# Stores and loads of the attention stacks issued by GpSimd in place of SyncE, with the static plan made anew

**Profiler page.** One profiled execution on the slowest core, in us unless ns is written; L12 is line 12 of the kernel. 1 busy time (PEld: TensorE's weight loads), 2 busy tenths in 40 slices (PEclk: granted clock), 3 DMA queues, 4 the chain that ended last, 5 costly groups with the idle time before them and its releaser, 6 DMA issues. The chain is left out here.

```text
span 577.9 us, 15518 instructions; the slowest of 8 cores (571.5 to 577.9 us)
## 1 busy us (share of the span) xinstructions
PE 491.4 (85%) x5812; PEld 267.1 (46%) x5812; DVE 444.9 (77%) x1194; ACT 391.2 (68%) x688; POOL 184.2 (32%) x429
## 2 busy tenths in 40 slices
PE   1446888899999998999899989999999668998987
PEld 0233344353454444535345445444354444555887
DVE  6727898979987968997997898999974658973531
ACT  1221673678789687868788789777689535668873
POOL 0153331606344354443452363514227400020000
PEclk9856697999999999899999999999999986999998
DMA  7497503001340312220160052221000221100000
GB/s 174 122 217 196 139 3 89 2 2 38 103 102 2 99 44 54 86 70 1 38 188 17 3 139 56 78 58 39 2 3 1 82 61 45 28 3 3 1 6 5
DMA packets 33086, 34.68 MB, mean 60 GB/s; under 512 B 8125, under 2 KB 27366, under 8 KB 32598
## 3 DMA queue, kind: packets, MB, share of 16 engines
q1 hardware_dynamic: 33014, 33.71, 22.5%
HBM read 23.20 MB, written 10.29 MB: 58 GB/s over the span
## 5 line engine op out<-in xcount | busy, mean ns | idle before, releaser
L1367 DVE TENSOR_REDUCE top<-banks 128x1 f32<-128x512 f32 (+2 forms) x496 | 284.2, 627 | 23.2 <-PE banks L1342 15.7
L1454 ACT ACTIVATE probs<-banks 128x512 f32<-128x512 f32 (+4 forms) x403 | 249.9, 684 | 74.3 <-PE banks L1423 43.6
L1482 PE MATMUL bank_pv<-probs,values 128*18 128x256 f32 (+2 forms) x2304 | 148.8, 353 | 2.3 <-POOL probs L1461 1.9
L1461 POOL TENSOR_SCALAR_AFFINE_SELECT probs<-probs 128x512 f32<-128x512 f32 x96 | 60.8, 638 | 177.0 <-ACT probs L1454 176.8
L1335 PE MATMUL banks<-k_first,q_stack 56*128 56x512 f16 (+3 forms) x416 | 72.4, 367 | 12.2 <-DVE top L1367 6.8
L1423 PE MATMUL banks<-q_stack,k_first 58*128 58x256 f16 (+3 forms) x704 | 70.6, 277 | 11.7 <-DMA q_stack<-neg_top 5.0
L1482 PEld LDWEIGHTS bank_pv<-probs,values 128*18 128x18 f32 x2304 | 50.2, 97 | 48.2 <-issue 27.0
L1335 PEld LDWEIGHTS banks<-k_first,q_stack 56*128 56x128 f16 x416 | 19.6, 95 | 61.6 <-issue 24.9
L1423 PEld LDWEIGHTS banks<-q_stack,k_first 58*128 58x128 f16 x704 | 25.8, 95 | 47.1 <-ACT probs L1454 15.0
L1164 POOL TENSOR_TENSOR split_q<-work,split_q 128x256 f16<-128x256 f32 (+2 forms) x20 | 15.7, 784 | 68.3 <-ACT split_q L1127 68.2
L1342 PE MATMUL banks<-ident,mask_b 64*128 64x64 bf16 (+1 forms) x576 | 36.4, 204 | 0.0
(11 more groups left out here) (158 smaller groups left out, 694.8 us busy)
## 6 DMA issues: line engine op xcount, KB each, us to landing
we<-in_we SPq DMA_DIRECT2D x9, 512.0 KB, 3.6
q_scratch<-split_q SPq DMA_DIRECT2D x11, 256.0 KB, 2.7
q_stack<-q_scratch SPq DMA_DIRECT2D x12, 224.0 KB
k_scratch<-split_k SPq DMA_DIRECT2D x8, 256.0 KB, 2.8
w<-in_wd SPq DMA_DIRECT2D x8, 256.0 KB, 5.3
k_scratch<-split_k SPq DMA_DIRECT2D x16, 128.0 KB, 2.0
q_stack<-q_scratch SPq DMA_DIRECT2D x4, 448.0 KB
k_first<-k_scratch SPq DMA_DIRECT2D x6, 256.0 KB
```

The lines of the kernel that those rows point to most:

```text
L1367: nc.vector.reduce_max(dst[:, half * HM + heads[0]:half * HM + heads[0] + len(heads), qt], bank_of("max", q, i)[:, 0:len(heads) * n].rearr ...
L1454: last = nc.scalar.activation(dst, src, ACT.Exp, scale=exp_scale)
L1461: nc.gpsimd.affine_select(out=tile, in_=tile, compare_op=ALU.is_ge, fill=0.0, base=0, pattern=[[0, G], [1, P]], channel_multiplier=-1).the ...
L1482: last = nc.tensor.matmul(bank_pv[r % len(bank_pv)][32 * g:32 * g + 2 * V_COLS, first + lo:first + hi], values[:, par, x, s // 2 * G + g, ...
```

**Starting point.**

- median time: 580.39 us (578.93 to 617.37, three executions)
- profiled execution: 579.78 us, span 577.9 us
- spans of the cores: 571.5 to 577.9 us, granted clock 0.935 to 0.952
- busy: PE, DVE, ACT, POOL: 491.4, 444.9, 391.2, 184.2 us
- chain that ended last: PE 14%, DVE 4%, ACT 3%, issue 1% of the span
- DMA: 34.68 MB, all but 0.97 MB in one queue, 22.5% of 16 engines' span

**Reference program.**

```python
q = sh(xn @ Wq.T + bq); k = sh(xn @ Wk.T + bk); v = sh(xn @ Wv.T + bv)      # 16 heads of 8
rel = einsum('bhqd,ld->bhql', q + u, _pos_emb(S))
scores = (einsum('bhqd,bhkd->bhqk', q, k) + _rel_shift(rel, S, S)) * 8 ** -0.5
p = softmax(where(causal, scores, NEG))
h = h + einsum('bhqk,bhkd->bhqd', p, v) @ Wo.T + bo
h = h + gelu(_ln(h) @ W1.T + b1) @ W2.T + b2                                # four times, xn = _ln(h)
y = scale * (shared(x2) + sum_e gate_e * expert_e(x2)); out = x + y         # last, own 256 tokens
```

**Modification.** Stores (`store`) and loads (`load`) are taken out of SyncE's stream and put into GpSimd's, with the same waits, sizes and targets; the planner's stages for them move with them. All other DMAs stay on SyncE. In the planner, `lag` and `ring_time` are changed, and all constants in SOONER are new, so the order on every engine can differ. The diff, with the renaming of `sp` to `pool` inside `store` and `load` cut:

```diff
@@ SOONER (all constants replaced; those of the moved stages)
-          ("sp", "load"): -148, ("sp", "store"): 10063, ("pool", "low"): -11611, ("pool", "mask"): 3016, ("pool", "d"): -2197
+          ("pool", "load"): -2304, ("pool", "store"): 19607, ("pool", "low"): 44111, ("pool", "mask"): 21781, ("pool", "d"): -22347
...
     def lag(self, other):
         if self.name[0] in TRANSFERS:
-            return 30 if other.name[0] in TRANSFERS and other.name[0] != "load" and self.name[0] != "shift" \
-                else LANDING.get(self.name[0], 1500)
+            in_turn = other.name[0] in TRANSFERS and (self.name[0], other.name[0]) not in (("store", "load"), ("shift", "shift"))
+            return 30 if in_turn else LANDING.get(self.name[0], 1500)
...
     if name[0] in ("store", "load"):
...
-        return (slots + keys) * (1.42 if name[0] == "load" else 1.1) / (1 + (name[0] == "load" and in_haste(name[1])))
+        return (slots + keys) * (1.42 if name[0] == "load" else 1.1) \
+            * ((HH - HM if name[2] else HM) / HH if name[0] == "load" and in_haste(name[1]) else 1)
...
     if has_queries(k):
-        add("sp", ("store", k, "q"), (3 + in_haste(k)) * ISSUE, ("pool", ("low", k, "q")), (low_engine(k, "rel"), ("low", k, "rel")),
-            k and ("sp", ("store", before, "k")))
-    add("sp", ("store", k, "k"), 2 * ISSUE, (low_engine(k, "k"), ("low", k, "k")),
-        ("sp", ("store", k, "q")) if has_queries(k) else ("sp", ("store", before, "k")))
+        add("pool", ("store", k, "q"), (3 + in_haste(k)) * ISSUE, ("pool", ("low", k, "q")), (low_engine(k, "rel"), ("low", k, "rel")),
+            k and ("pool", ("store", before, "k")))
+    add("pool", ("store", k, "k"), 2 * ISSUE, (low_engine(k, "k"), ("low", k, "k")),
+        ("pool", ("store", k, "q")) if has_queries(k) else ("pool", ("store", before, "k")))
...
-        add("sp", ("load", k, half), HALVES * (1 + has_queries(k)) * 450, ("sp", ("store", k, "k")), ...
+        add("pool", ("load", k, half), HALVES * (1 + has_queries(k)) * 450, ("pool", ("store", k, "k")), ...
...
-        def load(sp, k, part):
+        def load(pool, k, part):
...
-            sp.wait_ge(split_out, STORES_TO[k])
+            pool.wait_ge(split_out, STORES_TO[k])
             if freed_by(k) is not None:
-                wait_product(sp, *last_score(freed_by(k)))
+                wait_product(pool, *last_score(freed_by(k)))
...
-            {"mask": pool_mask, "a": pool_a, "d": d_pool,
+            {"mask": pool_mask, "store": store, "load": load, "a": pool_a, "d": d_pool,
...
-             "wd": load_d_weights, "we": load_expert, "store": store, "load": load, "shift": move_shift,
+             "wd": load_d_weights, "we": load_expert, "shift": move_shift,
```

More of the change, by code:

```diff
@@ L272 @@
 SLACK = {"pe": 300, "act": 200, "dve": 300, "pool": 300, "sp": 300}
[L276 to L280, removed]
[3 rows of a table removed]
[L284 to L287, removed]
+SOONER = {("act", "a"): 1189, ("act", "b2"): -8600, ("act", "copy"): -2440, ("act", "d"): -38819,
+          ("act", "exp"): 8040, ("act", "gates"): 2251, ("act", "gelu"): -1803, ("act", "high"): -13328,
+          ("act", "score"): -1869, ("act", "up"): -6760, ("act", "x2"): -2123, ("dve", "a"): 6362,
+          ("dve", "choose"): 7252, ("dve", "d"): -3799, ("dve", "down"): 328, ("dve", "input"): -749,
+          ("dve", "logits"): -6746, ("dve", "low"): -1337, ("dve", "max"): -345, ("dve", "router"): 1279,
+          ("dve", "top"): -4009, ("dve", "x"): 1233, ("dve", "x_centre"): 4641, ("pe", "a"): 2349,
[3 rows of a table added]
+          ("pool", "a"): 457, ("pool", "d"): -22347, ("pool", "load"): -2304, ("pool", "low"): 44111,
+          ("pool", "mask"): 21781, ("pool", "store"): 19607, ("sp", "first"): 586, ("sp", "late"): 10562,
+          ("sp", "out"): -3214, ("sp", "rot"): -14495, ("sp", "shift"): -6423, ("sp", "wa"): 3632,
+          ("sp", "wd"): -2867, ("sp", "we"): -2395}
 class Stage:
@@ L371, in all_stages @@
     for name, n in ((("rot",), 1), (("wd", 0), 5), (("late",), 9), (("wa", 1), 2), (("wd", 1), 5)):
-        add("sp", name, n * ISSUE, ("sp", ("load", 0, 1)))
+        add("sp", name, n * ISSUE, ("pool", ("load", 0, 1)))
     for l in range(2, L):
@@ L444, in a_stages @@
             ("dve", ("a", k, "rel")) if what == "rel" else ("act", ("a", k, what)),
-            k and ("sp", ("store", before, "k")), k and has_queries(before) and ("sp", ("store", before, "q")))
+            k and ("pool", ("store", before, "k")), k and has_queries(before) and ("pool", ("store", before, "q")))
         add(engine, ("low", k, what), 200 + (1.9 if engine == "pool" else 1.05) * columns, ("act", ("high", k, what)))
     if has_queries(k):
-        add("sp", ("store", k, "q"), (3 + in_haste(k)) * ISSUE, ("pool", ("low", k, "q")), (low_engine(k, "rel"), ("low", k, "rel")),
-            k and ("sp", ("store", before, "k")))
-    add("sp", ("store", k, "k"), 2 * ISSUE, (low_engine(k, "k"), ("low", k, "k")),
-        ("sp", ("store", k, "q")) if has_queries(k) else ("sp", ("store", before, "k")))
+        add("pool", ("store", k, "q"), (3 + in_haste(k)) * ISSUE, ("pool", ("low", k, "q")), (low_engine(k, "rel"), ("low", k, "rel")),
+            k and ("pool", ("store", before, "k")))
+    add("pool", ("store", k, "k"), 2 * ISSUE, (low_engine(k, "k"), ("low", k, "k")),
+        ("pool", ("store", k, "q")) if has_queries(k) else ("pool", ("store", before, "k")))
     free = freed_by(k)
     for half in range(1 + in_haste(k)):
-        last = ("sp", ("load", k, 0)) if half else k and ("sp", ("load", before, int(in_haste(before))))
-        add("sp", ("load", k, half), HALVES * (1 + has_queries(k)) * 450, ("sp", ("store", k, "k")), has_queries(k) and ("sp", ("store", k, "q")), last,
+        last = ("pool", ("load", k, 0)) if half else k and ("pool", ("load", before, int(in_haste(before))))
+        add("pool", ("load", k, half), HALVES * (1 + has_queries(k)) * 450, ("pool", ("store", k, "k")), has_queries(k) and ("pool", ("store", k, "q")), last,
             free is not None and ("pe", last_score(free)))
@@ L466, in quad_stages @@
             add("pe", ("max", q, i), in_rows(len(heads) * columns) + 10 + diag * (10 + in_rows(P * len(heads))),
-                i == 0 and ("sp", load_of(k, s)), q == i == 0 and ("sp", ("table",)), last and ("pe", (*last[:2], last[2] - 1 if last[2] % 2 else last[2])),
+                i == 0 and ("pool", load_of(k, s)), q == i == 0 and ("sp", ("table",)), last and ("pe", (*last[:2], last[2] - 1 if last[2] % 2 else last[2])),
                 bank="dve", shape="rows")
@@ L476, in quad_stages @@
     else:
-        add("sp", ("shift", q), 2 * ISSUE, ("dve", ("top", q)), ("sp", ("load", 0, 1)))
+        add("sp", ("shift", q), 2 * ISSUE, ("dve", ("top", q)), ("pool", ("load", 0, 1)))
     for u in range(n_units(k)):
@@ L1164, in low, with store @@
             ops.tensor_tensor(parts[1], x, parts[0], ALU.subtract).then_inc(low_done[what], 1)
-        def store(sp, k, what):
+        def store(pool, k, what):
             if what == "k":
                 width = len(block_tiles(k)) * P
-                sp.wait_ge(low_done["k"], k + 1)
+                pool.wait_ge(low_done["k"], k + 1)
                 for i in range(2):
-                    sp.dma_start(k_scratch[k][2 * i:2 * i + 2].rearrange("r c t -> c r t"),
+                    pool.dma_start(k_scratch[k][2 * i:2 * i + 2].rearrange("r c t -> c r t"),
                                  split_k[:, i:i + 1, 0:width].broadcast_to((P, 2, width))).then_inc(split_out, 16)
@@ L1174, in store @@
             nq = query_columns(k)
-            sp.wait_ge(low_done["q"], n_query(k))
+            pool.wait_ge(low_done["q"], n_query(k))
             if in_haste(k):
                 for slot in (0, 2):
-                    sp.dma_start(q_scratch[k][slot:slot + 2].rearrange("a c t -> c a t"), split_q[:, 0, :, 0:nq])\
+                    pool.dma_start(q_scratch[k][slot:slot + 2].rearrange("a c t -> c a t"), split_q[:, 0, :, 0:nq])\
                       .then_inc(split_out, 16)
-                sp.wait_ge(low_done["rel"], n_query(k))
-                sp.dma_start(q_scratch[k][4:6].rearrange("a c t -> c a t"), split_q[:, 1, :, 0:nq]).then_inc(split_out, 16)
-                sp.dma_start(q_scratch[k][6:7].rearrange("a c t -> c a t"), split_q[:, 1, 0:1, 0:nq])\
+                pool.wait_ge(low_done["rel"], n_query(k))
+                pool.dma_start(q_scratch[k][4:6].rearrange("a c t -> c a t"), split_q[:, 1, :, 0:nq]).then_inc(split_out, 16)
+                pool.dma_start(q_scratch[k][6:7].rearrange("a c t -> c a t"), split_q[:, 1, 0:1, 0:nq])\
                   .then_inc(split_out, 16)
                 return
-            sp.wait_ge(low_done["rel"], n_query(k))
+            pool.wait_ge(low_done["rel"], n_query(k))
             parts = split_q[:, :, :, 0:nq].rearrange("p w a t -> p (w a) t")
             for slot, src in ((2, parts), (0, parts[:, 0:2, :]), (6, parts[:, 2:3, :])):
```

(12 more changed lines are left out.)

**After the run.** Change in run time: +4.6%.

| | before | after |
|---|---|---|
| median time | 579.74 us (4 executions) | 606.99 us (602.4 to 607.59, 4 executions) |
| ratio, 95% interval | | 1.0458, 1.0392 to 1.0524 |
| spans of the cores, profiled execution | 571.5 to 577.9 us | 591.3 to 605.6 us |
| PE, DVE, ACT, POOL busy | 491.4, 444.9, 391.2, 184.2 us | 498.1, 445.9, 391.8, 253.7 us |

What follows compares the result with a forecast made beforehand. The array was taken to bound the middle (PE busy 85%), with serial stretches adding straight to the end. 580.4 + 4 (start) + 2 (last projection) + 10 (middle) - 4 (shift rows) = 592, shaded to 588 us, range 568 to 610.

Steps and rivals of the forecast that it cites:

- no change within 2%: Whole kernel: the outcome class of a time within 2% of the one before, given a chance of 0.39.
- the start was priced at 4 us: Six stores and first four loads on the chain: slower issues on GpSimd, 0.8 us each, add about 4 us.
- I take 4 us: Array's waits for shift rows, 13.9 us in all: no longer queued behind stores and loads, they give back 4 us.
- ten issues at the start: Six stores and the first four loads at the start, on SyncE: said to be issued in 5.5 us.
- The plan's new order I take as nothing.: Planner's new order of the work: taken to cost or gain nothing.
- The middle was to lose 10 us: Ten middle projections: five issues and four loads before masks in each, 1 us of each reaching the array, 10 us.
- The issue on GpSimd: Price of one transfer issue on GpSimd, estimated from its own instructions at 0.8 us.
- GpSimd's share of 41%: GpSimd: about 50 us of issues on top of 184.2, some 41% of the span, so no bottleneck.
- The 2 us at the last projection: Last projection, a serial stretch near 481 us: slower issues on GpSimd add 2 us.
- the ring of mask tiles: GpSimd's masks have a ring of four tiles ahead, so the forecast was shaded from 592 to 588 us.

**Why the prediction was wrong.**

The prediction said 588 us, with 568 to 610 as its range and no change within 2% as its likeliest class. The kernel took 606.99 us, ratio 1.0458: slower by 27 us where 8 were forecast, near the upper end of the range.

The main cause of the outcome is the move of stores and loads from SyncE's queue to GpSimd's. With the new order of all work kept and the 113 transfers put back on SyncE's queue, the kernel took 589.49 us, ratio 1.0149, so the move costs 3.1 points of 4.6, about 18 us. The other 1.5 points, some 9 us, are the new order. The two do not simply add: in the order of the kernel before, the move alone cost 33 us (613.67 us, ratio 1.0562), and the new order then gives 7 us back. Either way the move is the larger part.

How the move costs its time in the new order, by medians of the eight cores, the changed kernel against the same order on SyncE's queue. The first key product is the array's first scores, which need the first stack loads; shift rows are the small DMAs that carry negated maxima into the query stack; the residual additions end the attention and feed-forward blocks:

| stretch | later by | what the traces show in it |
|---|---|---|
| to the first key product | 10.2 us | it starts at 40.1 us in place of 29.8; 32.7 with a wait that holds SyncE's late loads back |
| from there to the 2nd residual addition | -5.9 us | the array waits 1.7 us for shift rows in place of 11.7; on core 3 it waits 2.7 us for masks in place of none |
| 2nd to 4th | 6.1 us | two waits for shift rows beside stores and stack loads, on core 3 of 1.2 and 4.3 us; none on SyncE's queue |
| 4th to 22nd (last) | 2.9 us | not taken apart |

The 13.3 us of the medians are 17.5 in the time of the slowest core, since the start hits the cores unequally (first key product at 37.0 to 44.9 us after, at 28.0 to 30.8 with the transfers on SyncE). So about 7 us of the start are the late loads that ran beside the first stores, and 3 us GpSimd's issues and landings.

Three runs price single parts by the ratios. Holding the late loads back took 0.8 points (4.6 us) off the change, and holding one stack load behind the shift rows ahead of it another 0.3; both differences lie within the intervals. Keeping GpSimd busy as long without its transfers added 0.8 points (4.9 us) to the order on SyncE's queue, just clear of them; but its one long wait, 4.0 us for centred activations near 35.6 us, is not in the changed kernel. So the price of the move as a whole is measured, and its parts by the ratios are estimates. The 1.1 points that they leave were not isolated.

The landings are slower on GpSimd's queue for stores of every size. In the same order (medians of the slowest core), from issue to landing, query stores of 256 KB took 3.7 us in place of 3.3, and key stores of 128 KB 2.7 in place of 2.0. The Trainium skill, page "DMA: Bandwidth & Descriptors", section "Latency and other measured facts", gives about 1 us to the first byte from GpSimd and about 0.6 us from SyncE. The measured differences of 0.4 and 0.7 us have the same sign and are as large or larger.

Point by point:

- The step that failed by its reason: the start was priced at 4 us, for slower issues alone. The first key product came 10.2 us later than in the same order on SyncE's queue. SyncE's stream had held 22 weight and table loads behind the first stack loads merely by their place in it; freed, they ran beside the stores, and on core 3 it took 9.8 us from the key stores' issue to the first load, where the same order on SyncE took 4.6. With a wait that holds them back it took 6.5 us, the first key product came 7.4 us earlier, and the kernel took 600.84 us (ratio 1.0378). The other 3 us are left to the issues and landings. That the second addition is only 4.3 us late, near the 4 forecast, is luck: shift rows gave 10 us back. The prediction read the instructions that moved and not those that stayed. (Its ten issues at the start take 4.4 us in the trace before, not 5.5.)
- The credit that failed, in the order it was read from: "I take 4 us" for shift rows that no longer queue behind stores and loads. In the order before there was little to free. The sum of 13.9 us that it began with counted the same landings for the array and for its weight loader; the array alone waited 3.0 to 5.3 us on the eight cores, and with the move alone 4.8 to 7.2. The mechanism is real all the same: in the new order, the move shortened these waits from 16.7 to 22.8 us to 14.2 to 17.7 (eight cores). With all transfers on SyncE, shift rows that were ready at 43.5 us were issued at 49.55, behind late loads and stores; after the move they went out at once, and the wait behind them fell from 7.2 to 1.1 us. But new waits came, for a separate queue is no separate transport: 4 KB of shift rows, issued at the same time as a stack load of 1.4 MB on the other queue, landed in 7.57 us; with the load held until they had landed, in 1.55 us. The Trainium skill, page "DMA: Bandwidth & Descriptors", section "Issuing engines are not separate DMA queues", says that DMAs of all issuing engines run on the same 16 DMA engines and interleave, and that a second issuer saves only issue time. The trace agrees, with 7.57 against 1.55 us.
- The step that failed in size: "The plan's new order I take as nothing." On SyncE's queue it costs 1.5 points, 9 us. It is 3.0 us ahead of the kernel before at the second addition and loses most between the 8th and the 10th (50.1 us in place of 44.7). With the later stack loads cut to a quarter of their columns that stretch took 47.5 us; the rest of the cause is open.
- The middle was to lose 10 us by issues ahead of GpSimd's masks. In the old order the move does make masks late by about that much (waits of 10.8 to 13.0 us in place of 1.8 to 2.2), but in that order the kernel lost 33 us in all. In the changed kernel the array waits 3.1 to 3.6 us for them, in the same order on SyncE's queue 0.6.
- The issue on GpSimd was estimated at 0.8 us and measured 0.615; GpSimd's share of 41% was reckoned at SyncE's price and came out at 42%.
- The 2 us at the last projection: from the 18th to the 22nd addition the kernel after took 78.3 us and the kernel before 75.4, but the new order on SyncE's queue also 78.2, so in this order nothing of it is the queue's. In the order before, the move adds 2.5 us there (77.9).
- Without its credit of 4 us and the 4 us more that it took off for the ring of mask tiles, which rests on no row, the prediction's price for the move was 16 us, against 18 measured in the new order and 33 in the old. That the 16 are near the 18 is in part luck, as the parts differ.

**What to carry to other kernels.**

A queue is also an order: before transfers leave an instruction stream, list what stood behind them in it, for it will now run beside them, and give it a semaphore where the order mattered. A small transfer that the array waits for is best issued ahead of the large one. In one queue it can be held up by what is listed before it (6 us here until its issue), and on a queue of its own it still shares the DMA engines (7.57 us to land beside a stack load, 1.55 without). Where a planner in the kernel makes the order, split the change in two by keeping either order and moving the instructions alone, or a difference of the order is read as one of the engine.

**What the runs showed of the hardware.**

A stall of the array was followed by a lower clock of TensorE. Core 3, after, from 159 to 174 us (PE, PEld, DVE, ACT and POOL busy, granted clock, DMA share, GB/s):

```profile
159.00:164.00 5.00, 3.61 (x58) 1.46 (x56) 4.40 (x8) 3.51 (x8) 4.79 (x8) 1.00 0.77 176
164.00:169.00 5.00, 2.13 (x16) 0.68 (x16) 0.38 (x1) 1.09 (x2) 0.00 (x0) 0.56 0.51 115
169.00:174.00 5.00, 5.00 (x41) 2.59 (x40) 2.88 (x6) 3.06 (x7) 0.00 (x0) 0.75 0.01 3
```

The array stood for 4.3 us in its wait for the shift rows, until 166.87 us. In the stretch that holds most of this wait the granted clock was 0.56 of 2.4 GHz, near its lower level of 1.2 GHz, and in the next, with the array busy all the time, 0.75. With both waits added (late loads, and the stack load behind the shift rows) no 5 us stretch of that stage fell below 1.00. On the slowest cores the array's busy time as a whole was 491.4 us before and 498.1 after for the same 5812 products.

An issue on GpSimd's queue took 0.51 to 0.56 us for a stack load and 0.72 or 0.73 us for 51 of the 59 stores (means of their groups); on SyncE's queue the first stores and loads took 0.36 to 0.50 us each.
